# A graph attention kernel: last block's fourth row group multiplied by itself at the end

**Profiler page.** How to read it: one execution, slowest core, us unless ns; L and a number is a source line. 1 busy time by engine, 2 the same in 40 slices (tenths; PEclk the granted TensorE clock), 3 DMA queues, 4 the chain that set the end, 5 groups by cost and what they waited for, 6 DMA issues and landing times.

```text
span 999.8 us, 17029 instructions
## 1 busy us (share of the span) xinstructions
PE 976.1 (98%) x4776; PEld 473.9 (47%) x4776; DVE 797.9 (80%) x1753; ACT 878.6 (88%) x1582; POOL 203.6 (20%) x263
## 2 busy tenths in 40 slices
PE   8999999999999999999999999999999999999992
PEld 6876454444444444444444444444444444444441
DVE  6999999888787878788787878797887878787945
ACT  6899998989897989889897989899888989899972
POOL 0210221222221222222222212222122222121000
PEclk9999999999999999999999999999999999999997
DMA  9963999999999999999998999999999999997000
GB/s 212 227 110 65 199 214 212 175 198 169 168 169 183 168 191 151 184 151 184 166 170 165 169 192 165 182 153 182 159 188 157 168 166 170 202 155 141 1 22 24
DMA packets 157523, 160.66 MB, mean 161 GB/s; under 512 B 5391, under 2 KB 153358, under 8 KB 157454
## 3 DMA queue, kind: packets, MB, share of 16 engines
q0 software_dynamic: 135168, 134.23, 83.5%
q1 hardware_dynamic: 21950, 25.30, 8.9%
q10 hardware_dynamic: 336, 0.39, 0.1%
HBM read 285.73 MB, written 8.39 MB: 294 GB/s over the span
## 4 chain that ended last, share of the span: by engine, by line
PE 93%; DVE 3%; ACT 2%; SPq 1%; DMA 1%; issue 1%; ACTq 0%; DVEq 0%
PE psum L724 84%; PE psum L655 5%; PE psum L740 1%; PE psum L643 1%; ACT ms L505 1%; DVE mT L1009 1%; DMA xz<-in_x 1%; DVE gbuf L975 1%; PE psum L696 0%; ACT gbuf L484 0%; DVE raw L989 0%; SPq L328 0%; DVE xz L1250 0%; SPq L324 0%; DVE junk_v L1208 0%
## 5 line engine op out<-in xcount | busy, mean ns | idle before, releaser
L724 PE MATMUL psum<-gbuf,ms 128*128 128x512 f16 x4032 | 873.2, 379 | 0.3 <-ACT ms L505 0.3
L505 ACT ACTIVATE ms<-mT,s 128x512 bf16<-128x512 bf16 x1024 | 672.6, 712 | 62.0 <-PE psum L724 19.5
L724 PEld LDWEIGHTS psum<-gbuf,ms 128*128 128x128 bf16 x4032 | 393.0, 98 | 476.0 <-DVE gbuf L975 3.6
L1009 DVE STREAM_TRANSPOSE mT<-xz 128x2048 uint32<-128x2048 uint32 x62 | 143.3, 2311 | 96.4 <-ACT ms L505 92.4
L386 POOL DMA_DIRECT2D raw<-in_adj x132 | 123.4, 942 | 362.8 <-DVE mT L1009 335.1
L1009 DVE STREAM_TRANSPOSE mT<-raw 128x2048 uint32<-128x2048 uint32 x66 | 152.3, 2309 | 5.9 <-ACT ms L505 1.8
L386 POOL DMA_DIRECT2D xz<-in_adj x124 | 79.3, 645 | 337.4 <-DVE mT L1009 307.4
L989 DVE TENSOR_SCALAR raw<-raw 128x8192 bf16<-128x8192 bf16 x32 | 73.2, 2286 | 3.9 <-issue 1.9
L989 DVE TENSOR_SCALAR xz<-xz 128x8192 bf16<-128x8192 bf16 x31 | 70.4, 2271 | 0.0
L655 PE MATMUL psum<-wg,gbuf 128*128 128x276 f32 x256 | 65.7, 398 | 2.3 <-ACT gbuf L443 1.0
L655 PEld LDWEIGHTS psum<-wg,gbuf 128*128 128x128 f32 x256 | 45.8, 189 | 12.5 <-ACT gbuf L443 1.5
(11 more groups left out here) (162 smaller groups left out, 489.4 us busy)
## 6 DMA issues: line engine op xcount, KB each, us to landing
raw<-in_adj POOLq DMA_DIRECT2D x132, 512.0 KB, 9.2
xz<-in_adj POOLq DMA_DIRECT2D x124, 512.0 KB, 9.1
xz<-in_x SPq DMA_DIRECT2D x16, 512.0 KB, 3.6
out_rows<-xz SPq DMA_DIRECT2D x15, 512.0 KB, 3.7
xz<-in_x SPq DMA_DIRECT2D x28, 256.0 KB, 12.9
xz<-in_x SPq DMA_DIRECT2D x4, 128.0 KB, 2.8
out_rows<-xz SPq DMA_DIRECT2D x4, 128.0 KB, 2.3
xz<-in_x ACTq DMA_DIRECT2D x4, 64.0 KB, 3.2
```

Of the source, the lines that this page charges most:

```text
L505: act.activation(ms[:, (u % 2) * UT + j, :], src, ACT.Copy, scale=factor[:, u * UT + j:u * UT + j + 1]).then_inc(scaled, 1)
L724: i = pe.matmul(acc[b][k][:, :], ms[:, t % SLOTS, k * P:(k + 1) * P], g[:, t, :, :].rearrange("p s d -> p (s d)"), start=(t == 0), stop=(t ...
L1009: dve.transpose(mT[u % 2][:, :, :, :], src[:, u % 2]).then_inc(transposed, 1)
```

**Starting point.**

| | before |
|---|---|
| measured time, median of 3 | 1001.25 us |
| time of the profiled execution | 1001.51 us |
| span of the profiled execution | 999.8 us |
| TensorE (PE) busy | 976.1 us, 98% |
| ScalarE (ACT) busy | 878.6 us, 88% |
| VectorE (DVE) busy | 797.9 us, 80% |
| last product ends | 981.1 us |
| last VectorE instruction ends | 995.63 us |

**Computes.**

```python
h = h_in @ W_att
e = h @ a_att[:F_] + (h @ a_att[F_:]).T
att = jnp.where(adj > 0, e, MASK_FILL)
att = jax.nn.softmax(att, axis=1)
h_prime = att @ h                      # 8192 x 8192 times 8192 x 256
emb = proj(jax.nn.elu(h_prime), c)
out = expmap0(jax.nn.sigmoid(logmap0(emb, c)), c)
x = x + out
```

**Modification.** In the last block TensorE multiplies three row groups over all 64 tiles first, then the fourth alone over all 64. Since the scaled tiles of units 0 to 5 are overwritten by then, VectorE writes the fourth group's piece of them, scaled, to a buffer `late`, and ScalarE scales only 384 of the 512 columns in those units. The logarithm, tanh, sums and finish of block 14 go behind the last block's scaling. The last block's row work from the norm on is done in two batches: three row groups, then the fourth. The last two blocks are taken out of the loops of VectorE and ScalarE.

```diff
 TensorE
-                main(BLOCKS - 1, 1, last=True)
+                pe.wait_ge(acc_read, (BLOCKS - 2) * RT)
+                multiply_last(BLOCKS - 1, 1)
...
+                for t in range(TILES - UT):
+                    pe.wait_ge(scaled, ib * TILES + (t + 1))
+                    for k in range(RT - 1):
+                        i = add(t, k, ms[:, t % SLOTS, k * P:(k + 1) * P])
+                    i.then_inc(multiplied, 1)
+                for k in range(RT - 1):
+                    for t in range(TILES - UT, TILES):
+                        pe.wait_ge(scaled, ib * TILES + (t + 1))
+                        i = add(t, k, ms[:, t % SLOTS, k * P:(k + 1) * P])
+                    i.then_inc(row_summed, 1)
+                k = RT - 1
+                for t in range(TILES):
+                    if t < KEPT * UT:
+                        if t % UT == 0:
+                            pe.wait_ge(late_scaled, t // UT + 1)
+                        rows = late[:, t, :]
+                    else:
+                        rows = ms[:, t % SLOTS, k * P:(k + 1) * P]
+                    i = add(t, k, rows)
+                i.then_inc(row_summed, 1)
 ScalarE
-                exp_square_rows(BLOCKS - 1, 1)
-                for f in (ln_rows, tanh_rows, cosh_rows):
-                    f(BLOCKS - 1, 1)
+                main(BLOCKS - 2, 0, True)
+                j = BLOCKS - 1
+                for u in range(UNITS):
+                    scale_unit(j, u, EDGE if u < KEPT else IB)
+                    for k in {2: (0, 1), 3: (2, 3)}.get(u, ()):
+                        exp_row(j - 1, 0, k)
+                    if u == 5:
+                        square_rows(j - 1, 0)
+                ln_rows(j - 1, 0)
+                tanh_rows(j - 1, 0)
+                exp_row(j, 1, 0)
+                exp_row(j, 1, 1)
+                square_row(j, 1, 0)
+                exp_row(j, 1, 2)
+                square_row(j, 1, 1)
+                square_row(j, 1, 2)
+                ln_rows(j, 1, EARLY, 0)
+                tanh_rows(j, 1, EARLY, 0)
+                cosh_rows(j - 1, 0)
+                exp_row(j, 1, 3)
+                square_row(j, 1, 3)
+                cosh_rows(j, 1, EARLY, 0)
+                ln_rows(j, 1, LATE, 1)
+                tanh_rows(j, 1, LATE, 1)
+                cosh_rows(j, 1, LATE, 1)
 VectorE
+            def late_copy(ib, u):
+                n = ib * UNITS + u
+                dve.wait_ge(transposed, n + 1)
+                mv = mT[u % 2][:, :, :, :].bitcast(BF16)
+                src = mv[:, :, EDGE // B32:, :].rearrange("p m g (i e) -> p m e (g i)", e=2)
+                dst = late[:, u * UT:(u + 1) * UT, :].rearrange("p (m e) i -> p m e i", e=2)
+                factor = beta[:, u * UT:(u + 1) * UT].rearrange("p (m e) -> p m e", e=2).unsqueeze(3)
+                dve.tensor_tensor(dst, src, factor.broadcast_to([P, UM, 2, P]), ALU.mult).then_inc(late_scaled, 1)
...
-                j = BLOCKS - 2
-                finish(j, j // 2, 0)
                 j = BLOCKS - 1
-                for k in range(RT):
-                    normalise_row(j, 1, k)
-                    elu_row(j, 1, k)
-                elu_norm(j)
-                tanh_scale(j)
-                sigmoid(j, 1)
-                finish_by_rows(j, j // 2, 1)
+                main(j - 1, j // 2, 0, True)
+                last_turns(j, j // 2, 1)
+                elu_norm(j - 1)
+                tanh_scale(j - 1)
+                normalise_row(j, 1, 0)
+                normalise_row(j, 1, 1)
+                elu_row(j, 1, 0)
+                normalise_row(j, 1, 2)
+                elu_row(j, 1, 1)
+                elu_row(j, 1, 2)
+                elu_norm(j, EARLY, 0)
+                tanh_scale(j, EARLY, 0)
+                sigmoid(j - 1, 0)
+                sums = Chain(dve, v_sig, j * N_SIG)
+                sigmoid_sums(sums, j, 1, EARLY)
+                before = finish_factors(j - 1, ALL, 0)
+                sigmoid_root(sums, EARLY)
+                dve.wait_ge(xt_loaded[0], (j // 2 + 1) * 16)
+                before.settle()
+                finish_row(0, 0)
+                normalise_row(j, 1, 3)
+                finish_row(0, 1)
+                elu_row(j, 1, 3)
+                finish_row(0, 2)
+                finish_row(0, 3)
+                finish_time(0, ALL).then_inc(rows_ready, 1)
+                elu_norm(j, LATE, 1)
+                own = finish_factors(j, EARLY, 0)
+                tanh_scale(j, LATE, 1)
+                dve.wait_ge(xt_loaded[1], (j // 2 + 1) * 16)
+                own.settle()
+                finish_time(1, EARLY)
+                for k in (0, 1):
+                    finish_row(1, k).then_inc(rows_ready, 1)
+                sigmoid(j, 1, LATE, base=j * N_SIG + (N_SIG - 2))
+                finish_row(1, 2).then_inc(rows_ready, 1)
+                own = finish_factors(j, LATE, 1)
+                own.settle()
+                finish_time(1, LATE)
+                finish_row(1, 3).then_inc(rows_ready, 1)
```

More of the change, by code:

```diff
@@ L255, in gnn_kernel @@
         scaled = sem("scaled")
+        late_scaled = sem("late_scaled")
         multiplied = sem("multiplied")
@@ L290, in squares @@
             return n + sum(i < n for i in BOTH) if by_act else n - sum(i < n for i in BOTH)
+        KEPT = UNITS - 2
+        EARLY, LATE = slice(0, RT - 1), slice(RT - 1, RT)
+        EDGE = (RT - 1) * P
+        late = xz[:, (TILES - 12) * D:TILES * D].bitcast(BF16).rearrange("p (t i) -> p t i", i=P)
         def sums_count(n):
@@ L485, in high_part, with scale_unit @@
                        .then_inc(split_high_a, 1)
-            def scale_unit(ib, u):
+            def scale_unit(ib, u, width=IB):
                 n = ib * UNITS + u
@@ L504, in scale_unit @@
                         act.wait_ge(multiplied, (n - 2) * UT + (j + 1))
-                    act.activation(ms[:, (u % 2) * UT + j, :], src, ACT.Copy,
+                    act.activation(ms[:, (u % 2) * UT + j, 0:width], src[:, 0:width], ACT.Copy,
                                    scale=factor[:, u * UT + j:u * UT + j + 1]).then_inc(scaled, 1)
@@ L511, in exp_rows, with exp_row, square_row @@
                     act.activation(erow[b][:, k, :], erow[b][:, k, :], ACT.Exp).then_inc(exp_ready, 1)
-            def exp_square_rows(j, b):
-                for k in range(RT):
[L515 to L520, removed]
+            def exp_row(j, b, k):
+                act.wait_ge(neg_ready, j * RT + (k + 1))
+                act.activation(erow[b][:, k, :], erow[b][:, k, :], ACT.Exp).then_inc(exp_ready, 1)
+            def square_row(j, b, k):
+                act.wait_ge(elu_ready, j * RT + (k + 1))
+                act.wait_ge(elu_squared, j * RT + k)
+                act.activation(junk_a[:, 0:D - 1], hrow[:, k, 1:D], ACT.Square,
+                               accum_out=e8[:, 0, k:k + 1]).then_inc(elu_squared, 1)
             def square_rows(j, b, serial=False):
@@ L528, in square_rows, with ln_rows, tanh_rows, cosh_rows @@
                                    accum_out=e8[:, 0, k:k + 1]).then_inc(elu_squared, 1)
[L530 to L536, removed]
+            def ln_rows(j, b, ks=slice(0, RT), batch=0):
+                act.wait_ge(ln_arg, j + (batch + 1))
+                act.activation(e8[:, 5, ks], e8[:, 5, ks], ACT.Ln).then_inc(ln_ready, 1)
+            def tanh_rows(j, b, ks=slice(0, RT), batch=0):
+                act.wait_ge(scale_ready, j + (batch + 1))
+                for k in range(ks.start, ks.stop):
                     act.activation(erow[b][:, k, :], hrow[:, k, :], ACT.Tanh,
                                    scale=e8[:, 6, k:k + 1]).then_inc(tanh_ready, 1)
-            def cosh_rows(j, b):
-                act.wait_ge(norm_ready, j + 1)
-                act.activation(e8[:, 10, 0:RT], e8[:, 8, 0:RT], ACT.Exp).then_inc(cosh_ready, 1)
+            def cosh_rows(j, b, ks=slice(0, RT), batch=0):
+                act.wait_ge(norm_ready, j + (batch + 1))
+                act.activation(e8[:, 10, ks], e8[:, 8, ks], ACT.Exp).then_inc(cosh_ready, 1)
             rows = {2: exp_rows, 3: square_rows, 4: ln_rows, 5: tanh_rows, 6: cosh_rows}
@@ L574, in _ @@
                 main(1, 1, True)
-                with act.Fori(0, BLOCKS // 2 - 1) as k:
+                with act.Fori(0, BLOCKS // 2 - 2) as k:
                     for b in range(2):
                         main(2 * k + 2 + b, b, True)
-                exp_square_rows(BLOCKS - 1, 1)
-                for f in (ln_rows, tanh_rows, cosh_rows):
-                    f(BLOCKS - 1, 1)
+                main(BLOCKS - 2, 0, True)
[23 more added lines that the diff above has]
+                cosh_rows(j, 1, LATE, 1)
             with act.Else():
@@ L734, in multiply, with multiply_last, add, main @@
                     node_sums(u)
-            def multiply_by_rows(ib, b, u):
-                for k in range(RT):
-                    for t in range(u * UT, TILES):
+            def multiply_last(ib, b):
+                def add(t, k, rows):
```

(93 more changed lines are left out.)

**After the run.** New time over old: 0.9986, so close to no change.

The changed kernel takes 1000.0 us (median of 18 runs, 998.67 to 1000.69) against 1001.23 us before (18 runs, 999.96 to 1002.19). The ratio is 0.9986, with a 95% interval from 0.998 to 0.9992: faster by 1.2 us, 0.14%, a small gain that is clear of the noise. The profiled execution took 999.45 us with a span of 997.7 us, 2.1 us less than the span before.

The account below looks back on a forecast made before the run. TensorE was taken to bound the kernel up to its last product at 981.1 us; then 2.6 us of VectorE lateness against 1.9 won in the chain and 0.6 to 0.9 at the store, near zero: 1000.9 us, range 998.6 to 1003.0.

Parts of the forecast that it names:

- TensorE stays fed: Last block on TensorE: its 256 products are fed without a gap and still end at 981.1 us.
- the six copies: New VectorE copies for the fourth row group, about 1.2 us each: three in its 3.84 us wait, three in spare time.
- ScalarE scales a quarter less: ScalarE's scaling in the last block: a quarter less in six units, full width again in units 6 and 7.
- The named way to a slower kernel: ScalarE's last scaling starts behind VectorE's fuller queue, TensorE waits 2 to 3 us, giving 1003.5 us; chance of slower 0.18.
- VectorE is late: VectorE's queue from the first row group at 964.0 takes 19.7 us, so the fourth starts at 983.7, 2.6 us late.
- The chain behind the fourth group: Work behind the last product: 12.6 us for one row group instead of 14.5 us, 1.9 us won.
- the other groups' work put between: Some foreign work placed within the work behind the last product; included in its 12.6 us, given no size of its own.
- The store: End of the kernel: the single last store starts sooner after its row than four queued ones, worth 0.6 to 0.9 us.
- The sum: Whole kernel: 2.6 us late against 1.9 won behind the last product and 0.6 to 0.9 at the end, near zero.

**Why the prediction was right, and where a term was mis-sized.**

The prediction said that the change nearly cancels itself: 1000.9 us, between 998.6 and 1003.0, most likely within 0.2%. Measured were 1000.0 us, 0.14% less than the 1001.23 us before: inside the range and within 0.2%, but with a gain of 1.2 us where the forecast had 0.35.

**The main cause.** The last block's fourth row group is multiplied last and its row work is a batch of its own, so from its normalisation on VectorE is done in 11.55 us instead of 14.51, and only one 128 KB store is left at the end instead of four in a queue (2.8 us instead of 4.2 from VectorE's last instruction to the end). Against that, VectorE takes the group 2.6 us after it is summed (983.39 for 980.81 us), since it still has the row work of block 14 (the last block but one) and of the first three groups in its queue. With block 14's sigmoid, sums and root left out the group was taken within 0.25 us and the time fell by 2.5 us, to 997.54 us. With the four groups in one batch again the gain was gone: 1001.27 us. With the four last stores held until the last row group was finished the time rose by 2.0 us, to 1002.0 us. What is left is the difference of a gain of about 4 us and a cost of 2.6 us.

**TensorE stays fed.** The prediction had the six copies fall into VectorE's waits and spare time, so that the last product ends when it did. Right in the outcome: it ended at 980.81 us, before at 981.09. The new copies took 1.23 us each (estimated 1.2). The first three were to fall into VectorE's wait of 3.84 us at the block's end; that wait shrank to 2.61 us only, and the rest of them went into other waits ahead of it. ScalarE waited 3.54 us for VectorE's turned unit at 940.72 us, and had the time for it: it ended its scaling at 951.81 + 9.89 = 961.70 us and no product waited. "ScalarE scales a quarter less" was right for columns, not for time: eight tiles of 384 columns took 4.16 us, 0.52 each, sixteen of 512 took 9.89 us, 0.62 each, 16% less. The named way to a slower kernel, TensorE waiting for the last scaling, did not happen, but it was near: with block 14's row work put back among the last block's units TensorE's last block took 4.0 us longer, and the kernel took 1000.66 us.

**VectorE is late.** Right in mechanism and size: 19.7 us of queue were added up from the first group at 964.0 to the fourth at 983.7 us; the trace has 963.58 to 983.39 us, 19.8 us. That the sum fits to 0.1 us is in part luck: the three normalisations took 6.9 us instead of 6.2, as VectorE waited 0.95 us in the first of them for ScalarE's tanh of block 14, and most other pieces were up to 0.2 us shorter than put down. Much of the queue is instructions of 0.15 to 0.20 us, and their time hardly depends on how many row groups one handles: the root's reciprocal took 0.20 us for eight columns and 0.17 for one. The Trainium skill, page "VectorE: DVE Perf Modes", section "The TRN2 errata — SBUF-src ops pay a fixed extra latency per instruction", says that VectorE's operations that read SBUF run slower than their specification "by a fixed cost per instruction, not by a constant factor"; these two durations, nearly equal for eight columns and one, agree with a cost that is mostly fixed. A second batch therefore costs its small operations almost in full again, and it is cheap only while VectorE would wait.

**The chain behind the fourth group.** This is the step that was mis-sized. The prediction had 12.6 us, a saving of 1.9; measured were 11.55 us, a saving of 3.0. The stages that shrink with one row group instead of four were sized about right, 2.8 us expected of them: tanh, sigmoid and sums went from 3.16 to 1.33 us and root to finish from 4.54 to 3.26 us, 3.1 us together. The error was to charge the other groups' work put between with about 0.9 us (12.6 us, where 14.5 less 2.8 leaves 11.7). It cost 0.15 us net up to the tanh (6.96 for 6.81 us), because it falls into waits that were there in any case: for the exponential, for the squares, and for the logarithm and the table load in front of the tanh. That load took 1.28 us with 0.02 us behind it (989.05 to 990.35 us). The Trainium skill, page "ScalarE: Activation LUTs", section "What ACT_TABLE_LOAD costs", has about 1283 ns for the load, which this agrees with, and about 1380 ns of drain besides, which no trace here shows at this place; the measurement decides.

**The store.** The prediction had 0.6 to 0.9 us won by a single last store; the two profiles show 1.4 us (4.2 to 2.8). But this term varies: with the four groups in one batch, which again had four stores in a row, the end came 3.6 us after VectorE's last instruction, not 4.2. What repeats is the issuing: the last issue ended 1.14 and 1.16 us behind VectorE's last instruction in these two kernels and 0.36 us in the changed one, which is 0.8 us. From that issue's end to the span's end it was 3.0 and 2.4 us against 2.4, and why it differs stays open. Between 0.8 and 1.4 us is what the runs support.

**The sum.** Lateness, chain and store gave +2.6 - 1.9 - 0.75, about zero. With the measured chain and store it is +2.6 - 3.0 - 0.8 to 1.4, which is -1.2 to -1.8 us; the medians differ by 1.2 us. The prediction put 1000.9 us beside a sum of about zero and gave no term for the 0.3 us between. Its two misses, 1.05 us in the chain and 0.05 to 0.65 us at the store, go the same way and are together about as large as the result, so the range and "within 0.2%" were met because both are wide against the terms; the gain itself was not forecast.

**What to carry to other kernels.**

In this kernel, splitting off a small last batch shortened the tail only by what scales with the batch, and it needs the engine of the row work to be free when the batch is ready. Add up that engine's whole queue from the point where its work becomes available to the point where the last batch should start, not only the chain behind the last product. Work moved out of one engine's full stretch lands in another's queue: compare the two delays (here 4.0 us of TensorE against 2.6 us of VectorE) rather than ask whether there is a gap. Work placed between the dependent steps of a chain of short operations can be nearly free: here it cost 0.15 us up to the tanh.

**What the runs showed of the hardware.**

- SyncE's four stores of 128 KB, issued with all rows ready, took 2.37 us to issue, about 0.6 us each, where the single issue of the block before, of 512 KB, is listed with 0.39 us; and the end came 5.6 us after VectorE's last instruction, instead of 2.8 us with three of the stores sent ahead. The time rose by 2.0 us from one changed wait.
- The stretch from the fourth group's normalisation to VectorE's last instruction was 11.55 us to 0.01 us in three kernels (the changed one, the one without block 14's sums, the one with the last stores held), whereas the start of the last block on TensorE differed by 1.3 us between the profiled executions (925.08 to 926.34 us) in code that none of these edits touched ahead of it. Stage lengths counted from a local event can be compared much more finely than whole times.
